# First attention: stacks two heads ahead, one maximum over 2048 scores, all splits on GpSimd

## The edit

Three sets of stacks replace two. Projections are made two heads ahead, one block every 16 units instead of four in the first four units; the two activations of a projection are put a unit apart, and its DMA moves run block by block. Both heads 0 and 1 are projected in the prologue. A query tile's 2048 scores go into all four banks, and one reduction takes them; a tile is due every 3 or 4 units, at times 6. The row clearing, the partial maxima and the second reduction go. GpSimd does every split; `LAG` is 4 and there are 7 probability buffers instead of 5.

```diff
-LAG = 3
-PBUF = 5
+LAG = 4
+PBUF = 7
+SETS = 3
...
-ON_VECTOR = (3, 8, 13)
-PROJ_AT = {0: 0, 1: 1, 2: 2, 3: 3}
...
+PROJ_AT = {5 + 16 * n: n for n in range(NB)}
+FIRST_PROJ_AT = {n: n for n in range(NB)}
...
+MAX_FROM = 8
+MAX_AT = {MAX_FROM + 16 * (q // 4) + (0, 3, 7, 10)[q % 4]: q for q in range(NT)}
+CONTEXTS_AT = 6
...
+            def moves(f, n):
+
+                s, i = f % SETS, f * NB + n
+                sp.wait_ge(proj_done, i + 1)
+                move(blk(q_row[s], n)[0:HD, :], blk(k_stack[s], n)[HD:P, :], q_moved)
+                move(blk(q_upper[s], n)[HD:P, :], blk(k_stack[s], n)[HD:P, :], q_moved)
+                sp.wait_ge(split, i + 1)
+                move(blk(k_low[s], n)[0:HD, :], blk(q_stack[s], n)[0:HD, :], low_moved)
...
 TensorE
-            def maximum(g, p):
-                s = g % 2
-                nt, mb = max_pair(p)
...
-                ge(pe, max_taken, g * PAIRS + p - 1)
-                at = M_BANK + 2 * (p % 2)
+            def maximum(g, nt):
+
+                s = g % SETS
                 if nt == 0:
+                    pe.wait_ge(k_doubled, (g + 1) * NB * 16)
+                ge(pe, max_taken, g * NT + nt)
+                pe.wait_ge(proj_done, min(H * NB, (g + 1) * NB + nt // 4 + 1))
                 q = slice(nt * P, (nt + 1) * P)
+                for mb in range(0, NB, 2):
+                    pe.matmul(bank(M_BANK + mb), q_row[s][0:HD, q], blk(k_stack[s], mb)[0:HD, :], start=True, stop=True)
+                    mm = pe.matmul(bank(M_BANK + mb + 1), q_upper[s][HD:P, q], blk(k_stack[s], mb + 1)[HD:P, :], start=True,
+                                   stop=True)
+                mm.then_inc(max_mm, 1)
...
 GpSimd
             for u in range(UNITS):
-                if not lower_on_vector(u):
-                    lower(pool, u, low_pool)
+                pool.wait_ge(exp_done, u + 1)
+                ge(pool, pv_done, u + 1 - PBUF)
+                pool.tensor_tensor(blk(prob_low, u % PBUF), blk(prob, u % PBUF), blk(prob_high, u % PBUF),
+                                   ALU.subtract).then_inc(low_done, 1)
...
 VectorE
-            def maximum(g, p):
-                nt, mb = max_pair(p)
-                at = M_BANK + 2 * (p % 2)
-                dve.wait_ge(max_mm, g * PAIRS + p + 1)
-                dve.reduce_max(maxima[:, nt * NB + mb:nt * NB + mb + 2], ps[:, at:at + 2, :], AX_X).then_inc(max_taken, 1)
+            def maximum(g, nt):
+                at = (g % 2) * NT + nt
+                dve.wait_ge(max_mm, g * NT + nt + 1)
+                dve.reduce_max(top[:, at:at + 1], ps[:, M_BANK:M_BANK + NB, :].rearrange("p b w -> p (b w)"),
+                               AX_X).then_inc(max_taken, 1)
```

More of the change, by code:

```diff
@@ L612, in max_pair @@
[L612 to L616, removed]
-VALUE_UNITS = NT * 2
[L620 to L629, removed]
-def jobs_of(h):
-    jobs = dict(ROWS_AT) if h < H - 1 else {}
-    if h >= 0 and not h == 0:
-        jobs |= TURN[h % 2] if h < H else TURN[0]
+PROJ_AT = {5 + 16 * n: n for n in range(NB)}
@@ new lines, with maxima_at @@
+FIRST_PROJ_AT = {n: n for n in range(NB)}
+VALUE_UNITS = NT * 2
+VALUES_AT = {k: [] for k in range(STEPS)}
+for _v in range(VALUE_UNITS):
+    VALUES_AT[4 + _v // 2 if _v < 8 else 8 + (_v - 8) * 2].append(_v)
+MAX_FROM = 8
+MAX_AT = {MAX_FROM + 16 * (q // 4) + (0, 3, 7, 10)[q % 4]: q for q in range(NT)}
+CONTEXTS_AT = 6
+def maxima_at(h, k):
+    at = []
+    if k + STEPS in MAX_AT and 0 <= h < H:
+        at.append((h, MAX_AT[k + STEPS]))
+    if k in MAX_AT and h + 1 < H:
+        at.append((h + 1, MAX_AT[k]))
+    return at
@@ new lines, in projection_at @@
+def projection_at(h, k):
+    if h == -1 and k in FIRST_PROJ_AT:
+        return 0, FIRST_PROJ_AT[k]
+    if k in PROJ_AT and h + 2 < H:
+        return h + 2, PROJ_AT[k]
+def jobs_of(h):
+    jobs = {}
+    if 0 <= h < H:
+        jobs[8] = ("N", h, 1)
+    if h + 1 < H:
+        jobs[40] = ("N", h + 1, 0)
+    if h % 2 and 0 < h < H:
+        for n in range(NB - 1):
+            jobs[16 * n + 25] = ("T", h // 2, n)
+            jobs[16 * n + 29] = ("W", h // 2, n)
+    if h % 2 == 0 and h > 0:
+        jobs[9] = ("T", h // 2 - 1, NB - 1)
+        jobs[13] = ("W", h // 2 - 1, NB - 1)
@@ L637, in jobs_of @@
     return dict(sorted(jobs.items()))
-JOB = {}
+JOB, JOB_AT = {}, {}
 for _h in range(-1, H + 1):
-    for _k in jobs_of(_h):
-        JOB[_h, _k] = len(JOB)
-SCORE_USES = []
+    for _k, _what in jobs_of(_h).items():
+        JOB[_what] = len(JOB)
+        JOB_AT[_h, _k] = _what
+SHARED_USES = []
 for _h in range(-1, H + 1):
@@ L650 @@
         if 0 <= _h < H:
[L651 to L654, removed]
+            SHARED_USES.append(("unit", _h * STEPS + _k))
+        if (_h, _k) in JOB_AT:
+            SHARED_USES.append(("job", JOB[JOB_AT[_h, _k]]))
+USE_OF = {use: n for n, use in enumerate(SHARED_USES)}
 def attention_of_first_block(nc, K):
@@ L664, in attention_of_first_block @@
         sem = lambda n: ctx.enter_context(nc.semaphore(n))
[L665 to L672, removed]
+        some = lambda n, w, dt=F32, c=2: [sb(f"{n}{s}", w, dt) for s in range(c)]
+        q_stack, k_stack, q_row, k_low = (some(n, N, F16, SETS) for n in ("q_stack", "k_stack", "q_row", "k_low"))
+        q_upper = some("q_upper", N, F16, SETS)
+        w_kq, w_high, w_low = some("w_kq", P), some("w_high", P, F16), some("w_low", P, F16)
+        head_cols = some("head_cols", 2)
+        kq_cols = some("kq_cols", 2)
         wo = sb("a0_wo", D)
-        kq32 = two("kq32_", BLK)
-        maxima, top = sb("maxima", NT * NB), sb("top", NT)
+        kq32 = some("kq32_", BLK)
+        top = sb("top", 2 * NT)
         row = sb("minus_max", 2 * P, F16, NT // 2)
         prob, prob_low = sb("prob", PBUF * BLK), sb("prob_low", PBUF * BLK, F16)
-        o_rz = two("o_rz", TPB)
+        o_rz = some("o_rz", TPB)
         ctxt = sb("contexts", NT * P)
@@ L743, in move, with send_row @@
                 sp.dma_start(dst, src).then_inc(done, 16)
+            def moves(f, n):
[5 more added lines that the diff above has]
+                move(blk(k_low[s], n)[0:HD, :], blk(q_stack[s], n)[0:HD, :], low_moved)
+                sp.wait_ge(q_moved, (i + 1) * QM)
+                ge(sp, k_doubled, i * 16)
+                move(blk(k_stack[s], n)[HD:P, :], blk(k_stack[s], n)[0:HD, :], k_doubled)
+                sp.wait_ge(low_moved, (i + 1) * 16)
+                ge(sp, high_moved, i * 16)
+                move(blk(q_stack[s], n)[0:HD, :], blk(q_row[s], n)[0:HD, :], high_moved)
+            def send_row(g, n):
+                sp.wait_ge(job_done, JOB["N", g, n] + 1)
+                move(q_row[g % SETS][HD:HD + 1, n * 2 * BLK:(n + 1) * 2 * BLK], row[:, n * P:(n + 1) * P], row_sent[n])
             sp.dma_start(bv, K.a0_bv).then_inc(v_loaded, 16)
@@ L751, in _ @@
             move(v_bias[1:2, :].bitcast(F32), v_bias_low[:, :].bitcast(F32), v_bias_ready)
-            sp.wait_ge(constants_set, ZEROS_SET)
+            for n in range(NB):
+                moves(0, n)
             for h in range(-1, H):
-                g, s = h + 1, (h + 1) % 2
-                if g < H:
-                    ge(sp, scored, h * STEPS)
[L758 to L779, removed]
@@ L780, in _ @@
+                f = h + 2
+                if h + 3 < H:
+                    sp.wait_ge(head_step, (h + 1) * HEAD_STEPS + COLS_SET)
+                    load(h + 3)
+                if f < H:
+                    ge(sp, scored, h * STEPS)
+                if h >= 0:
+                    send_row(h, 1)
+                if f < H:
+                    moves(f, 0)
                 if 0 < h and h % 2 == 0:
-                    sp.wait_ge(job_ready, JOB[h, LAST_W] + 1)
+                    sp.wait_ge(job_ready, JOB["W", h // 2 - 1, NB - 1] + 1)
@@ L783, in _ @@
                     load_wo(h // 2)
[L784 to L788, removed]
+                if f < H:
+                    moves(f, 1)
+                if h + 1 < H:
+                    send_row(h + 1, 0)
+                if f < H:
+                    moves(f, 2)
+                    moves(f, 3)
@@ L843, in unit_of_values, with scores @@
                 pe.matmul(out, all_ones[:, :], blk(v_bias, half), start=False, stop=True).then_inc(v_mm, 1)
-            def scores(h, k):
-                u, s = h * STEPS + k, h % 2
+            def scores(u):
+                h, k = divmod(u, STEPS)
+                s = h % SETS
                 nb, mt = divmod(k, NT)
@@ L851, in scores @@
                 if k == 0:
-                    pe.wait_ge(low_moved, h * 16 + 16)
-                    pe.wait_ge(high_moved, h * 16 + 16)
+                    pe.wait_ge(low_moved, (h + 1) * NB * 16)
+                    pe.wait_ge(high_moved, (h + 1) * NB * 16)
                 if k % (2 * NT) == 0:
                     pe.wait_ge(row_sent[nb // 2], h * 16 + 16)
-                score_bank_free(pe, ("unit", u))
+                shared_bank_free(pe, ("unit", u))
                 m = slice(mt * P, (mt + 1) * P)
```

(141 more changed lines are left out.)

88 lines of the change are left out of this document (30 added, 58 removed).

## The computation

```python
Q = (x @ Wq.T + bq).reshape(B, N, H, HD)      # H, HD, D = 16, 64, 128; N = 2048
K = (x @ Wk.T + bk).reshape(B, N, H, HD)
V = (x @ Wv.T + bv).reshape(B, N, H, HD)
scores = jnp.einsum('bnhd,bmhd->bhnm', Q, K)
scores = scores * (SCALE * adaptive_scale)[None, :, None, None] / TEMP
w = jax.nn.softmax(scores, axis=-1)
attn = jnp.einsum('bhnm,bmhd->bnhd', w, V).reshape(B, N, H * HD)
y = x + (attn @ Wo.T + bo)
...
return (y - mu) / jnp.sqrt(var + EPS) * gamma + beta
```

## Where the time went without the edit

| what | number |
|---|---|
| median time of three runs | 1876.28 us |
| profiled execution, its own time | 1880.79 us |
| its span | 1878.9 us |
| TensorE busy, share of the span | 1684.3 us, 90% |
| VectorE busy | 1318.7 us, 70% |
| GpSimd busy | 1207.4 us, 64% |
| ScalarE busy | 1085.4 us, 58% |
| VectorE's 192 splits | 175.0 us |
| granted TensorE clock, 757 to 767 us (a head's first units) | 0.93 |
| the same, 767 to 777 us | 0.90 |
| the same, 777 to 837 us | 1.00 |

### Its profile

The page is one execution under the profiler, slowest core; times in us unless marked ns, Lnnn a source line. Parts: engine busy times, 40 slices in busy tenths (PEclk is TensorE's granted clock), DMA queues, the critical chain, the costliest instruction groups (busy, mean ns, idle before and its releaser), DMA issues. The chain is left out here.

```text
span 1878.9 us, 44305 instructions
## 1 busy us (share of the span) xinstructions
PE 1684.3 (90%) x17733; PEld 996.8 (53%) x17733; DVE 1318.7 (70%) x1800; ACT 1085.4 (58%) x1888; POOL 1207.4 (64%) x1063
## 2 busy tenths in 40 slices
PE   4798894999999999999999999999999998498998
PEld 2576661345555555555555555555555555255886
DVE  5598886776767768667676676776867753653777
ACT  2487774755556555655556655555565566275554
POOL 2255553677767767767776776866776787023996
PEclk8699997999999999999999999999999999689999
DMA  1111101011010010100101101011010100002221
GB/s 58 58 57 67 45 23 44 4 28 31 2 33 13 21 33 2 32 15 20 31 2 32 26 7 33 2 31 28 7 31 2 31 2 20 17 1 79 77 84 54
DMA packets 42074, 55.68 MB, mean 30 GB/s; under 512 B 10106, under 2 KB 34818, under 8 KB 39683
## 3 DMA queue, kind: packets, MB, share of 16 engines
q1 hardware_dynamic: 41876, 52.93, 10.1%
HBM read 30.61 MB, written 1.19 MB: 17 GB/s over the span
## 5 line engine op out<-in xcount | busy, mean ns | idle before, releaser
L721 POOL TENSOR_TENSOR prob_low<-prob 128x512 f16<-128x512 f32 x832 | 889.5, 1091 | 327.6 <-ACT prob L945 323.6
L945 ACT ACTIVATE prob<-ps 128x512 f32<-128x512 f32 x1024 | 611.9, 600 | 507.2 <-PE ps L860 506.9
L1030 DVE TENSOR_REDUCE maxima<-ps 128x2 f32<-128x1024 f32 x512 | 625.3, 1223 | 238.6 <-PE ps L888 233.6
L808 PE MATMUL ps<-values,prob 128*128 128x65 f16 x4096 | 492.0, 195 | 22.1 <-DVE prob_low L721 20.2
L808 PEld LDWEIGHTS ps<-values,prob 128*128 128x128 bf16 x4096 | 382.0, 98 | 214.6 <-issue 60.3
L810 PE MATMUL ps<-values,prob 128*128 128x64 f16 x4096 | 487.7, 196 | 0.0
L811 PE MATMUL ps<-values,prob_low 128*128 128x65 f16 x4096 | 484.4, 193 | 0.0
L859 PE MATMUL ps<-q_stack,k_stack 128*128 128x512 f16 x1024 | 392.3, 383 | 39.5 <-ACT prob L945 19.3
L810 PEld LDWEIGHTS ps<-values,prob 128*128 128x128 bf16 x4096 | 387.5, 98 | 59.7 <-issue 5.0
L860 PE MATMUL ps<-q_row,k_low 65*128 65x512 f16 x1024 | 394.6, 385 | 0.0
L811 PEld LDWEIGHTS ps<-values,prob_low 128*128 128x128 f16 x4096 | 387.4, 100 | 0.0
(11 more groups left out here) (241 smaller groups left out, 2294.5 us busy)
## 6 DMA issues: line engine op xcount, KB each, us to landing
f_weight<-combine SPq DMA_DIRECT2D x17, 1024.0 KB, 4.7
f_w_raw<-in_f_w SPq DMA_DIRECT2D x16, 256.0 KB, 2.7
q_row<-k_stack SPq DMA_DIRECT2D x64, 64.0 KB, 2.0
q_upper<-k_stack SPq DMA_DIRECT2D x64, 64.0 KB, 2.0
k_stack<-k_stack SPq DMA_DIRECT2D x64, 64.0 KB, 2.0
k_low<-q_stack SPq DMA_DIRECT2D x16, 256.0 KB, 3.1
q_stack<-q_row SPq DMA_DIRECT2D x16, 256.0 KB, 3.0
f_w_raw<-in_f_w SPq DMA_DIRECT2D x27, 128.0 KB, 2.1
```

Source lines behind the costliest of these rows:

```text
L721: eng.tensor_tensor(blk(prob_low, u % PBUF), blk(prob, u % PBUF), blk(prob_high, u % PBUF), ALU.subtract).then_inc(done, 1)
L808: pe.matmul(o, buf(prob_high, j), v[:, 0:OW], start=(mt == 0 and j == 0), stop=False, skip_group_check=True)
L945: act.activation(blk(prob, u % PBUF), unit_bank(u), ACT.Exp).then_inc(exp_done, 1)
L1030: dve.reduce_max(maxima[:, nt * NB + mb:nt * NB + mb + 2], ps[:, at:at + 2, :], AX_X).then_inc(max_taken, 1)
```

## Timing with the edit

Change in run time: -4.9%.

The kernel after takes 1784.44 us (median of four runs, 1783.83 to 1786.88) against 1875.78 for the kernel before beside it: ratio 0.9512, 95% interval 0.9496 to 0.9529, so 91 us faster.

What follows compares the result with a forecast made beforehand. Mostly TensorE was taken to bound fifteen heads, with GpSimd nearly as full afterwards: 63 us gained there, less 13 in the last head and about 4 in the prologue, net 46, so 1830 us, between 1800 and 1864.

Steps and rivals of the forecast that it cites:

- TensorE's own sum of about 71 us a head: In fifteen heads: value and score matmuls 51 us; maxima (64 at 0.22), projections, transposes and output products bring it to about 71.
- Two nearly full engines: TensorE and GpSimd in fifteen heads, decoupled by seven buffers: about 73 us a head instead of 77.2, 63 us gained.
- 6 us of a head lost at its start: Four projections in a row hold ScalarE, scores wait for exponentials, the clock drops; spreading them removes most of this.
- The last head, 13 us longer: With all splits on GpSimd the last head takes 64 x 1.10 = 70 us instead of about 57.
- The 1.10 us per split: GpSimd's time per split in the last head, from nine back to back in 9.74 us plus a gap of 0.16.
- The 1.06 that the prediction used as its lower price: Lower GpSimd time per split: all 64 splits at 1.06 to 1.10 make 68 to 70 us a head.
- The prologue, 4 us longer: Before the attention, the prologue projects a second head: about 4 us lost.
- GpSimd as the price: GpSimd takes all 64 splits, 68 to 70 us a head, nearly TensorE's own sum; VectorE loses its 192.
- The way to the other side: Four banks without a second set: reductions 0.5 us late stall TensorE 8 us a head, near 1910 us; slower 0.10.

## Review

### Why the prediction was wrong

The way was right and the size was not: 46 us were forecast, 91 measured, and 1784.44 lies below the range of 1800 to 1864.

**The main cause of the measured gain** lies on TensorE, which takes its work in order: the fifteen heads that prepare a next one became 116.1 us shorter (1157.5 to 1041.4), because it had less work of its own and stood less behind late work of VectorE and ScalarE. The maxima matmuls now come four in a row instead of two; between other matmuls two take 0.42 us and four 0.63, which spares 3.3 us a head, 50 us in all by this estimate. The waits shown on TensorE in these heads fell from 59.3 us (112 waits) to 24.2 (42), with some 12 us more that the trace does not draw, and the granted clock was at half for 6.9 us in place of 37.5, worth 15 us at most.

How much each part is worth depends on what else is there. With the maxima put back in pairs alone, the kernel took 1803.84 us, only 19 more: these heads then took 1065.9 us with 7.1 us of shown waits, so there the joining nets about half of what it spares, as tiles of four banks bring waits of their own. But the kernel before with a lag of 4, 7 buffers, joined maxima and the new units for transposes and output products took 1811.92 us while the shown waits in these heads, 60.3 us, were no fewer than before; there, by the estimates above, joining and clock make the gain. Of the cures for the waits, projections put back in a row cost 62 us (32 where three of sixteen splits went to VectorE); the transposes and output products put back to their old units cost 6, but brought 51 when added to the kernel before with lag, buffers and joined maxima.

Point by point:

- *TensorE's own sum of about 71 us a head, taken over unchanged.* This is the step that failed. The sum fits pairs: with them put back, and nearly no waits, a head took 71.3 us. But it counted 64 maxima matmuls at 0.22 us each and put the change from two in a row to four at nothing. In fact two matmuls run side by side on half the array each, and the price is 0.10 us on entering and on leaving: 0.42 us a pair, 0.63 for four. The same 13 to 14 us a head came out before, by luck, and so nothing showed that it falls to 10 when four go together. The kernel after has about 67 us of own work a head (69.4 less 2.3 of waits and clock, an estimate). The 50 us left out are about what the forecast fell short, 45.
- *"Two nearly full engines", TensorE and a GpSimd with all splits, "should give about 73 us" a head.* Measured were 69.4, that is 15 x 3.6 = 54 us. The 2 us that it allowed above TensorE's own work were about right, with 2.3 estimated; the 71 below them was not.
- *6 us of a head lost at its start, in the burst of projections.* The size fits: 59.3 us of shown waits are 4.0 a head, with 1.3 not drawn and at most 1.2 from the clock. The place fits in part. Of the 59.3 us, 19.3 were for exponentials; 20.2 were for VectorE's splits and 18.1 for output products (the turned contexts times Wo, which VectorE adds up), which the prediction did not look at. Of two heads in a row, the one with three output products took 80.3 us and the other 74.0; in the kernel after they still differ by 2.3 (71.1 and 68.8), so about 4 of these 6.3 us could be saved. That the burst and its clock cost something was right: four projections in a row, put back where VectorE kept three of sixteen splits, cost 32 us.
- *The last head, 13 us longer.* It was 4.8 longer (58.4 to 63.2 us). The 1.10 us per split was read where splits on VectorE ran beside it: 20 of 48 splits of GpSimd looked at overlapped one of VectorE's there and took 1.21 us on average, the others 1.04. Unbroken runs of GpSimd in the kernel after take 1.00 to 1.02 a split (ten in 10.02 us). The 1.06 that the prediction used as its lower price stands in neither of its rows (1.09 and 1.08 to 1.10). The mechanism was right: with three of sixteen splits back on VectorE this head took 57.9 us.
- *The prologue, 4 us longer.* It was 14.5. VectorE's first reduction there started at 331.69 us against 319.47 before. The tile of four banks needs all four blocks of keys doubled, and the block-by-block moves, about 3.9 us a block one after the other, issue the last doubling at 329.11. With the maxima put back in pairs alone the first exponential started 6.6 us earlier than in the kernel after.
- *GpSimd as the price.* Right in kind: giving three of sixteen splits back to VectorE makes the kernel 17 us faster still. The change is faster in spite of this part of it. But the price is not only GpSimd's own time: in its unbroken runs it holds up VectorE, and TensorE's waits for tiles of maxima were 16.4 us in the fifteen heads with all splits on GpSimd and 5.8 with three of sixteen given back.
- *The way to the other side, 8 us a head through four banks without a second set.* The waits are there, 2.6 us in two heads shown on TensorE, a sixth of what that way supposed. They take back 1.3 of the 3.3 us a head that joining spares TensorE. The sum beside it does not come out either: 8 us more in each of fifteen heads, on the forecast of 1830, give 1950 and not 1910.

### What to carry to other kernels

Where one engine is busy 90% and takes its work in order, price a change on that engine from the distances between its starts at the very places that the change rearranges: two maxima matmuls among others cost 0.42 us and four 0.63, which a price of 0.22 each could not tell. Then list what its waits name in each kind of stretch (here heads with and without output products). A part that is good in the whole can be bad alone: joining the maxima cost 50 us with a lag of three units and gained 8 with four, so test parts in the order in which they unblock each other. And after a large gain, try its parts once more one by one: one of them cost 17 us.

### What the runs showed of the hardware

A VectorE operation between SBUF operands can be held until GpSimd, running its own without a gap, stops. With the projections put back in a row in the kernel after, a cast of 0.2 us took 7.83 and ended 0.09 us after a run of 51 GpSimd splits; in the kernel after itself a subtraction of 0.69 us took 3.24 and ended 0.54 us after a run of 18. Others in unbroken runs waited for one split only: a subtraction of 0.15 us took 0.99 and ended 0.01 us after the split beside it, with the next split already started. What makes the difference is not shown. With splits on both engines the longest cast was 0.86 us. Reductions from PSUM kept their 2.29 us. The Trainium skill, on the page GPSIMD Engine Reference under Specifications, says that GpSimd shares its SBUF interfaces with VectorE, with contention where VectorE runs in a two-port mode or has two SBUF inputs; the trace agrees for the subtractions, which have two SBUF inputs, and shows that the loser can wait for many operations and not for one. In which mode the cast ran is not seen in the trace.

Going from a matmul on 65 rows to a pair on 64 rows each, and on to one on 128, cost about 0.10 us each way, whether two or four stood between.
